# Query and key rows through a DRAM scratch, a fourth set of gated activations, and start-up work moved between engines

**Profile.** One profiled execution on the slowest core, in us unless ns is written; L12 is line 12 of the kernel. 1 busy time (PEld: TensorE's weight loads), 2 busy tenths in 40 slices (PEclk: granted clock), 3 DMA queues, 4 the chain that ended last, 5 costly groups with the idle time before them and its releaser, 6 DMA issues.

```text
span 556.4 us, 10465 instructions
## 1 busy us (share of the span) xinstructions
PE 505.6 (91%) x3376; PEld 381.1 (68%) x3376; DVE 409.6 (74%) x1317; ACT 309.7 (56%) x936; POOL 283.5 (51%) x548
## 2 busy tenths in 40 slices
PE   3885678989989998999999899998999999999996
PEld 2652236757767686777777677775786788788884
DVE  6649577986688798878978995898978554745443
ACT  2139796438557677783786578576686612212110
POOL 8528351644456555465754446665545534434442
PEclk9987576979989999999999899999999999999999
DMA  8786530220021002113000130220000000000000
GB/s 245 150 100 111 192 109 2 59 57 1 25 66 27 21 3 75 39 26 92 21 3 0 47 90 3 58 60 1 20 3 2 2 0 20 1 20 0 2 19 20
DMA packets 39095, 24.91 MB, mean 45 GB/s; under 512 B 6272, under 2 KB 37760, under 8 KB 39040
## 3 DMA queue, kind: packets, MB, share of 16 engines
q1 hardware_dynamic: 35872, 21.30, 15.0%
q0 software_dynamic: 1440, 2.16, 1.5%
q10 hardware_dynamic: 1728, 0.79, 1.3%
HBM read 9.22 MB, written 2.10 MB: 20 GB/s over the span
## 4 chain that ended last, share of the span: by engine, by line
PE 51%; DVE 23%; ACT 7%; SPq 6%; issue 5%; POOL 3%; DMA 3%; ACTq 1%; POOLq 0%; DVEq 0%
PE ps L1179 9%; PE ps L1192 9%; PE ps L1102 6%; PE ps L1212 5%; DVE ps L875 5%; PE ps L1081 4%; PE ps L1204 3%; PE ps L1036 3%; PE ps L1205 3%; ACT prob L710 3%; ACT ps L688 2%; SPq L456 2%; PE ps L1124 2%; SPq L503 2%; PE ps L1063 2%
## 5 line engine op out<-in xcount | busy, mean ns | idle before, releaser
L688 ACT ACTIVATE ps<-ps,shift 128x256 f32<-128x256 f32 (+3 forms) x256 | 128.9, 512 | 44.8 <-DVE shift L875 44.0
L875 DVE CUSTOM_DVE_ANT_0 ps<-ps,masks 128x256 f32<-128x256 f32 (+3 forms) x256 | 119.3, 514 | 14.5 <-PE ps L1065 12.2
L710 ACT ACTIVATE prob<-ps 128x512 f32<-128x512 f32 x160 | 83.9, 626 | 13.3 <-PE ps L1081 13.3
L1192 PE MATMUL ps<-um,b 128*128 128x256 f32 x320 | 85.2, 390 | 3.3 <-DVE act L960 3.1
L1179 PE MATMUL ps<-h2T,w 128*128 128x256 f32 x352 | 85.1, 383 | 0.2 <-ACT ps L688 0.2
L633 POOL TENSOR_TENSOR gsum<-act,pickWT 128x256 f32<-128x256 f32 (+1 forms) x48 | 38.0, 792 | 90.8 <-DVE act L960 90.3
L948 DVE SCALAR_TENSOR_TENSOR sil<-sil,ps 128x256 f32<-128x256 f32 (+1 forms) x96 | 39.8, 416 | 55.2 <-ACT sil L765 30.8
L1179 PEld LDWEIGHTS ps<-h2T,w 128*128 128x128 f32 x352 | 64.4, 190 | 10.8 <-issue 1.4
L885 DVE TENSOR_SCALAR prob<-prob 128x1536 f32<-128x1536 f32 (+1 forms) x48 | 52.6, 1107 | 24.9 <-POOL prob L607 16.8
L607 POOL TENSOR_SCALAR_AFFINE_SELECT prob<-prob 128x512 f32<-128x512 f32 x64 | 45.5, 729 | 49.6 <-ACT prob L710 49.5
L1192 PEld LDWEIGHTS ps<-um,b 128*128 128x128 f32 x320 | 57.9, 192 | 13.1 <-DVE um L941 2.4
(11 more groups left out here) (150 smaller groups left out, 888.6 us busy)
## 6 DMA issues: line engine op xcount, KB each, us to landing
QA<-qk_p SPq DMA_DIRECT2D x96, 64.0 KB, 2.6
KA<-qk_p SPq DMA_DIRECT2D x84, 64.0 KB, 2.6
result<-xs SPq DMA_DIRECT2D x8, 256.0 KB, 2.1
xs<-in_x SPq DMA_DIRECT2D x1, 1536.0 KB, 8.3
w<-in_w13T SPq DMA_DIRECT2D x1, 1408.0 KB, 7.4
prob<-in_wmod POOLq DMA_DIRECT2D x1, 1024.0 KB, 10.1
KA<-qk_p ACTq DMA_DIRECT2D x12, 64.0 KB, 6.0
QA<-lse_t SPq DMA_DIRECT2D x48, 4.0 KB, 1.7
```

What stands on the lines that cost most here:

```text
L688: last = activation(scores, scores, ACT.Exp, scale=-1.0, bias=shift[:, s % 2, h, blk % 2:blk % 2 + 1], accum_out=zsum[:, s % 2, h, blk % 2 ...
L710: activation(prob_of(s, g)[:, at * 512:(at + 1) * 512], bank_of("p2", s, i), ACT.Exp).then_inc(sem["p2_exp"], 1)
L875: last = nc.vector.tensor_tensor_reduce(out=scores, in0=scores, in1=qmask[:, S - wide:S], scale=-1.0, scalar=3.3e38, op0=ALU.add, op1=ALU. ...
L1192: last = mm(dst[:, j * HS:(j + 1) * HS], b13[:, c0 + j * P:c0 + (j + 1) * P], um[:, s % 2, 2 * slot + j, :], start=False, stop=True, skip_ ...
```

**Starting point.**

| what | value |
|---|---|
| median of 3 runs | 556.32 us (554.88 to 556.72) |
| the profiled execution's own time | 558.21 us |
| its span in the profile | 556.4 us |
| PE busy | 505.6 us (91%) |
| DVE busy | 409.6 us (74%) |
| ACT busy | 309.7 us (56%) |
| POOL busy | 283.5 us (51%) |
| mean granted TensorE clock | 0.951 of full speed |
| DMA, mean over the span | 45 GB/s |

**Computes.**

```python
mod = (silu(c) @ wmod).reshape(B, 6, 1, -1)
sa, ca, ga, sb, cb, gb = (mod[:, i] for i in range(6))   # ga, gb kept at least 0.25 from zero
h = layernorm(x) * (1 + ca) + sa
q, k, v = split(h @ in_proj.T + in_proj_bias)            # 16 heads
scores = q @ k.T / 4 + rel * slopes                      # causal
attn = maximum(softmax(scores), 1e-10)
x = x + ga * ((attn @ v) @ out_w.T + out_b)
h = layernorm(x) * (1 + cb) + sb
top_w, top_i = top_k(h @ gate_w.T, 2)                    # softmax of top_w gives we
for expert e:
    h1 = h @ w1.T + h @ A1.T @ B1.T * 2
    h3 = h @ w3.T + h @ A3.T @ B3.T * 2
    act = silu(h1) * h3
    acc += we * (act @ w2.T + act @ A2.T @ B2.T * 2)
x = x + gb * acc
```

**Change tried.** Queries and keys are no longer regrouped from SBUF to SBUF: all three parts of a tile are written to a scratch in DRAM by one DMA (`write`, and `write_k` for the first keys), and read back as rows, the queries by six DMAs as before and the keys by three in place of six. The three DMAs that place a logarithm row group become one, issued by ACT in place of SP. The feed-forward weights, `b_o` and `gate_w` are loaded in one place, `load 3`. The first part of `wmod` is loaded by ACT's queue. V is set to zero by DVE at the start, and the sum of V's blocks uses one tile. `NTURN` goes from 3 to 4. The matmuls that spread the gate rows over the partitions are planned after the ninth of the twelve first-pass score tiles of step 0, and other aims and costs of the plan are changed.

```diff
-    NTURN = 3
+    NTURN = 4
...
-        FIRST, PACE_A, FIRST_F, PACE_F, AHEAD = 24.3, (15.0, 25.2), 76.0, 9.72, 23.6
+        FIRST, PACE_A, FIRST_F, PACE_F, AHEAD = 26.8, (15.0, 25.2), 75.8, 9.57, 23.1
...
-            step("pe", "gwide", b, cost=0.86, aim=FIRST - 4 + b, after=[("grows",)], take=True)
+            step("pe", "gwide", b, cost=0.86, aim=FIRST + 10 + b, after=[("grows",), ("p1", 0, 8)], take=True)
...
+        scratch = nc.dram_tensor("qk_scratch", (NQK, 2, 3, P, HS), BF16, kind="Internal").ap()
...
-            for row, part in enumerate(PARTS_K):
-                queue.dma_start(KA[row * DH:(row + 1) * DH, keys_of(s // 2, s % 2), n * HK:(n + 1) * HK, :],
-                                qk_p[:, KT + n, part, :]).then_inc(sem[f"{landed}_{n}"], 16)
+            for row, many in K_RUNS:
+                queue.dma_start(KA[row * DH:(row + many) * DH, keys_of(s // 2, s % 2), n * HK:(n + 1) * HK, :],
+                                scratch[KT + n, s % 2, 0:many].rearrange("c (d h) q -> (c d) h q", d=DH)).then_inc(sem[f"{landed}_{n}"], 16)
...
+                elif kind == "write":
+                    s, n = key
+                    need("qk_split", 2 * s + n + 1)
+                    need(f"rows_landed_{n}", rows_landed(s - 2))
+                    for t in PAIRS[n][:1 if s == 0 else 2]:
+                        sp.dma_start(scratch[t, s % 2].rearrange("c p q -> p c q"), qk_p[:, t]).then_inc(sem[f"parts_out_{n}"], 16)
                 elif kind == "regroup":
                     s, n = key
-                    need("qk_split", 2 * s + n + 1)
+                    heads = slice(n * HK, (n + 1) * HK)
+                    sp.wait_ge(sem[f"parts_out_{n}"], 16 + 32 * s)
...
-                    for row, part in enumerate(PARTS_Q):
-                        sp.dma_start(QA[row * DH:(row + 1) * DH, s % 2, n * HK:(n + 1) * HK, :],
-                                     qk_p[:, n, part, :]).then_inc(sem[f"rows_landed_{n}"], 16)
+                    for row, many, part in Q_RUNS:
+                        for i in range(many):
+                            sp.dma_start(QA[(row + i) * DH:(row + i + 1) * DH, s % 2, heads, :],
+                                         scratch[n, s % 2, part].rearrange("(d h) q -> d h q", d=DH)).then_inc(sem[f"rows_landed_{n}"], 16)
...
-                elif kind == "lrow":
-                    s, k = key
-                    need("lse_evac", octet(s, k))
-                    for i in range(3):
-                        sp.dma_start(QA[R_NORM + i:R_NORM + i + 1, s % 2, k * HK:(k + 1) * HK, :].rearrange("o h (i q) -> o (h i) q", q=P),
-                                     lse_t[i * LC:(i + 1) * LC, :]).then_inc(sem["lse_landed"], 16)
...
-            load(wmod_s[:, :, 0:2 * D], wmod_v[:, :, 0:2 * D], "wmod_in")
-            nc.gpsimd.memset(V[:], 0.0).then_inc(sem["zero_done"], 1)
...
+            act.dma_start(wmod_s[:, :, 0:2 * D], wmod.rearrange("(k p) n -> p k n", p=P)[:, :, 0:2 * D]).then_inc(sem["wmod_in"], 16)
...
+                elif kind == "write_k":
+                    n, = key
+                    need("qk_split", n + 1)
+                    act.dma_start(scratch[KT + n, 0].rearrange("c p q -> p c q"), qk_p[:, KT + n]).then_inc(sem[f"keys_out_{n}"], 16)
                 elif kind == "regroup_k":
                     n, = key
-                    need("qk_split", n + 1)
+                    act.wait_ge(sem[f"keys_out_{n}"], 16)
                     rows_of_keys(act, 0, n, "first_keys_landed")
...
+                elif kind == "lrow":
+                    s, k = key
+                    need("lse_evac", octet(s, k))
+                    act.dma_start(QA[R_NORM:R_NORM + 3, s % 2, k * HK:(k + 1) * HK, :], lse_t[:]).then_inc(sem["lse_landed"], 16)
...
+            nc.vector.memset(V[:], 0.0).then_inc(sem["v_zero"], 1)
```

More of the change, by code:

```diff
@@ L119, in adaln_block @@
     K_RUNS = ((0, 3), (3, 2), (5, 1))
-    PARTS_Q = [part for _, many, part in Q_RUNS for _ in range(many)]
-    PARTS_K = [part for _, many in K_RUNS for part in range(many)]
+    Q_DMAS = sum(many for _, many, _ in Q_RUNS)
     def p1_units(u, g):
@@ L165, in rows_landed @@
     def rows_landed(s):
-        return 16 * (len(PARTS_Q) * (s + 1) + len(PARTS_K) * s)
+        return 16 * (Q_DMAS * (s + 1) + len(K_RUNS) * s)
     def octet(s, k):
@@ L176, in timetable @@
     def timetable():
-        FIRST, PACE_A, FIRST_F, PACE_F, AHEAD = 24.3, (15.0, 25.2), 76.0, 9.72, 23.6
-        SHIFT = dict(down_t=19, share=10, p2=-4, h1T=7, down_o=14, lse=-6, hi=-4, xhat2=-1, max=-1, pickT=5, h2=1, lora0=1, u=12, lcopy=-2, log=19, v=4, v_sb=-4, x1=-1, pick=-1, gw1=2, split=16, um1=2, lora1=4, qk=-2, exp2=-9, g1=-2, t1=-4, att=-6, t0=-2, weigh=4, s1=-14, lrow=-16, mask=-4, floor=1, logit=-1, regroup=-2, write=8, gw0=4, top=3, exp1=1, xhat1=4)
+        FIRST, PACE_A, FIRST_F, PACE_F, AHEAD = 26.8, (15.0, 25.2), 75.8, 9.57, 23.1
+        SHIFT = dict(down_t=27, share=10, p2=-12, h1T=7, down_o=22, lse=-11, hi=-4, xhat2=7, max=1, pickT=3, h2=-3, lora0=1, u=12, lcopy=-2, log=19, v=4, v_sb=-4, x1=-5, pick=-1, gw1=2, split=14, um1=2, lora1=4, exp2=-17, g1=-2, att=-7, t0=-2, weigh=2, s1=-14, lrow=-23, mask=-12, floor=2, logit=-1, regroup=6, write=8, gw0=4, top=3, xhat1=3, s0=4, pv=1, lset=-8, floor_d=-4, h1=-7, b2=16, result=-4, zinv=-8)
         t = Timetable(8, SHIFT)
         step = t.step
-        t.arrivals = {("in", n): at for n, at in dict(x=4.5, x2=8.5, wqkv=12.5, wmod=7.2, wmod_rest=17.0, rows=14.0).items()}
+        t.arrivals = {("in", n): at for n, at in dict(x=3.7, x2=8.5, wqkv=12.9, wmod=7.2, wmod_rest=17.0, rows=14.0).items()}
         start = [FIRST]
@@ L186, in timetable @@
             start.append(start[-1] + PACE_A[o // 2 % 2])
-        step("pe", "mod", 0, cost=4.5, aim=0, after=[("in", "wmod")], take=True)
+        step("pe", "mod", 0, cost=3.6, aim=0, after=[("in", "wmod")], take=True)
         step("dve", "modt", 0, cost=0.4, aim=1, after=[("mod", 0)], gives=("mod", 0))
-        step("pe", "mod", 1, cost=3.6, aim=FIRST - 6, after=[("in", "wmod_rest")], take=True)
+        step("pe", "mod", 1, cost=2.0, aim=FIRST - 6, after=[("in", "wmod_rest"), ("h1T", 1)], take=True)
         step("dve", "modt", 1, cost=0.4, aim=FIRST - 5, after=[("mod", 1)], gives=("mod", 1))
@@ L194, in timetable @@
         step("dve", "slopes", cost=3.2, aim=12, after=[("modt", 0)])
-        step("pool", "slope_rows", cost=8.0, aim=14, after=[("slopes",)], lag=3.0)
-        step("sp", "load", 1, cost=1.5, aim=12, lag=6.0)
-        step("pool", "load", 2, cost=4.5, aim=FIRST + 1, after=[("regroup", 0, 1)], lag=4.0)
+        step("pool", "slope_rows", cost=7.2, aim=14, after=[("slopes",)], lag=3.0)
+        step("pool", "load", 2, cost=4.2, aim=FIRST + 1, after=[("lse", 0, 1)], lag=4.0)
         step("sp", "load", 3, cost=4.0, aim=FIRST + 12, after=[("regroup", 1, 1)], lag=10.0)
@@ L201, in timetable @@
         for b in range(B):
-            step("pe", "gwide", b, cost=0.86, aim=FIRST - 4 + b, after=[("grows",)], take=True)
-            step("act", "gates", b, cost=0.5, aim=FIRST - 4 + b, after=[("gwide", b)], gives=("gwide", b))
+            step("pe", "gwide", b, cost=0.86, aim=FIRST + 10 + b, after=[("grows",), ("p1", 0, 8)], take=True)
+            step("act", "gates", b, cost=0.5, aim=FIRST + 10 + b, after=[("gwide", b)], gives=("gwide", b))
         for n, (first, many) in enumerate(LN1_BLOCKS):
@@ L207, in timetable @@
             step("act", "seed1", n, cost=0.15, aim=aim, after=[("stat", n)])
-            step("dve", "rstd1", n, cost=1.7, aim=aim, after=[("seed1", n)])
+            step("dve", "rstd1", n, cost=1.7, aim=aim, after=[("seed1", n), n == 1 and ("modt", 0)])
         for s in range(NST):
@@ L221, in timetable @@
                 step("pe", "qk", s, n, cost=1.75, aim=ahead + n, after=[("h1", s), ("in", "wqkv")], take=True)
-                step("act", "hi", s, n, cost=0.75, aim=ahead + n, after=[("qk", s, n), s and ("regroup", s - 1, n), s == 1 and ("regroup_k", n)])
+                step("act", "hi", s, n, cost=0.75, aim=ahead + n, after=[("qk", s, n), s and ("write", s - 1, n), s == 1 and ("write_k", n)])
                 step("dve", "split", s, n, cost=1.8, aim=ahead + n, after=[("hi", s, n)], gives=("qk", s, n))
                 if s == 0:
-                    step("act", "regroup_k", n, cost=3.0, aim=ahead + n, after=[("split", s, n)], lag=3.0)
-                step("sp", "regroup", s, n, cost=3.0 if s == 0 else 6.0, aim=ahead + n, after=[("split", s, n), s > 1 and ("p2", s - 2, N2[u] * (n + 1) // 2 - 1)], lag=3.0)
+                    step("act", "write_k", n, cost=0.8, aim=ahead + n, after=[("split", s, n)], lag=2.5)
+                step("sp", "write", s, n, cost=0.8 if s == 0 else 1.6, aim=ahead + n, after=[("split", s, n), s == 1 and ("regroup", 0, 1), s > 1 and ("regroup", s - 2, n)], lag=2.5)
+                if s == 0:
```

(47 more changed lines are left out.)

7 lines of the change are left out of this document (3 added, 4 removed).

**Effect.** The kernel now needs 1.1% more time.

The changed kernel took 561.19 us (median of 5 runs, 560.07 to 568.01) against 555.21 us for the kernel before on the same chip: a ratio of 1.0111, with a 95% interval of 1.0067 to 1.0155. It is slower, by 1.1% and clear of the noise; the forecast was 547 us, between 538 and 555.

The account below looks back on a forecast made before the run. It took TensorE to bound the kernel once feed-forward work has begun, and the start-up to set the time before. Gains of 4 + 5 + 1 = 10 us off 556.3 gave 546, stated as 547 us, between 538 and 555.

Parts of the forecast that it names:

- Scores move up, net gain 4 us.: Start-up: fewer key DMAs on ScalarE free most of 7.8 us, DRAM trip costs 4 us; net gain about 4 us.
- Logarithm rows 5 us earlier.: Start-up: issued by ScalarE at once, landing in 4.5 us, the rows arrive at about 60 us, not 65.04: 5 us.
- The time follows the first attention step.: Whole kernel: start-up sets the time before feed-forward work, so time follows the moment the first attention step ends.
- The fourth set of activations, 1 us.: Later stretches: takes away some of the 5 us of idle time per 100 us, a gain of 1 us.
- The way to the other side, 560 us.: Scratch round trip delays every step's rows, or TensorE waits mid-kernel, 1 us per eight steps: 560 us; slower 0.11.
- two named gains: Start-up: 4 us from the scores moving up and 5 us from the logarithm rows landing earlier.

Follow-up runs that it names:

- the plan's old numbers: The changed kernel with the start times, paces and table of shifts of the kernel before, all else as changed: 561.83 us, ratio 1.0087.
- the second profile of the changed kernel: Profile from a rerun of the changed kernel with no edit, as its first profile was of its longest run: 562.00 us, ratio 1.0088.

**Why the prediction was wrong.**

The forecast was 547 us; the changed kernel took 561.19 us, 1.1% more than before. The main cause is a step that the diff moved and to which the prediction gave no term: eight matmuls that spread the gate rows over the partitions, put between the score tiles of step 0, where TensorE had fallen to half clock. There they took 7.16 us, against 3.96 us ahead of the scores. With these matmuls put back ahead of the scores, the ratio fell from 1.0088 (1.0061 to 1.0115) to 1.0011 (0.9988 to 1.0033), which is nearly all of the loss. The traces show where it lies: with every matmul counted at its time at full clock, the changed kernel lost 4.4 us more than the kernel before up to the first feed-forward matmul, while TensorE was idle as long (29.74 against 29.46 us). So nearly all of it was lost to the clock, whose longest stretch at half speed went from 27.3 to 37.5 us, and 3.2 us of it are these eight matmuls' own longer time.

Two limits belong to this. Putting the matmuls back also changed the plan's order of other steps near the start, and their share wasn't separated. And in a kernel whose weights were held back the same move gained nothing (560.55 against 560.04 us): 3.2 us less were lost up to the first feed-forward matmul and 3.8 us more behind it.

**Scores move up, net gain 4 us.** They moved up by more: the first scores came at 33.43 us in place of 39.32, and the trip through DRAM cost about what was put down for it (the first write landed 3.53 us after its issue, against 4 us). The step that failed is that this lead would last to the logarithms. These were transposed at 55.89 us, 1.1 us later than before. On the way ScalarE waited 3.63 us for VectorE, which was splitting the next step's queries and keys, and spent 4.2 us at the gates, copying them and waiting for the matmuls that spread them. VectorE's part was 1.9 us longer than the same two instructions take elsewhere, while GpSimd was adding V's blocks beside it. That the hold at the gates by itself costs time isn't shown: with the plan's old numbers the gate matmuls ran among the scores as well, and the logarithms were transposed at 51.45 us.

**Logarithm rows 5 us earlier.** Two things were wrong. In the kernel before, the rows did not sit behind SyncE's regrouping, whose last DMA was issued by 53.43 us, before the logarithms were transposed; they sat behind the issue of the feed-forward weights, from 53.48 to 59.19 us. And the size of a landing was wrong: the 4.5 us had been read from rows issued at 60.50 us, 4 us before the last of the weights landed (64.55 us). ScalarE issued them at 57.25 us, nearly 6 us before that moment (63.06 us), and they landed after 7.49 us, at 64.74 us: 0.3 us earlier than before, and in both kernels shortly after the last of the weights. The Trainium skill, page "DMA: Bandwidth & Descriptors", section "Queues, rings and completion order", says that SyncE and ScalarE have rings on the same 16 DMA engines, and that a completion count is written only after all earlier writes of that engine, across its queues. The traces don't decide between this rule and plain sharing: with the plan's old numbers the rows landed at 59.78 us, ahead of weights that were issued before them and landed at 60.02 us and later.

That the rows can come earlier, and what it is worth, was seen with the gates put back, the weights held until the rows had landed and the rest of x issued ahead of them: the second pass began at 57.15 us, the first feed-forward matmul at 95.32 us, and the kernel took 552.72 us, ratio 0.9952 (0.9915 to 0.9988). Against the kernel with the gates alone put back (ratio 1.0011), in which every engine but SyncE has the same order, that is about 0.6%, or 3.3 us in place of 5. Its median clock was higher too, 0.963 against 0.953, and which part of the gain came by the clock wasn't separated.

**The time follows the first attention step.** Only in part. With the weights held back and the rest of x behind them, the first feed-forward matmul came at 99.97 us, and with the gates put back as well at 96.83 us, against 103.31 us; the times were 560.04 and 560.55 us. The changed kernel shows the same from the other side: its first feed-forward matmul came as early as before (103.31 against 103.35 us), with TensorE busy for as long (73.56 against 73.89 us), but at a clock of 0.75 against 0.80 and with 389 matmuls done in place of 437. The 48 that were missing had to be done later. And the order of what comes later has a price of its own. Between the first feed-forward matmul and the end, idle time and clock took 23.3 us before, 23.5 us in the changed kernel, 26.2 us with weights held and gates back, and 28.1 us with the plan's old numbers, which had done the most work by its first feed-forward matmul and was no faster (ratio 1.0087).

**The clock.** The prediction quoted a clock of 0.61 in the start-up and took it as given. It moved with the change. Over whole runs its median was 0.947 and 0.942 in the changed kernel (5 and 9 runs), 0.951 and 0.956 before (28 and 14 runs), and 0.953 with the gates put back. Counting each matmul at its time at full clock, the second profile of the changed kernel (span 561.0 us) lost 3.3 us more to the clock than the kernel before (556.4 us) and 1.4 us more to idle time.

**The fourth set of activations, 1 us.** Nothing was seen of it: from 300 to 400 us TensorE was busy for 94.98 us before and for 92.66 and 95.08 us in two profiles of the changed kernel. It wasn't tested alone.

**The way to the other side, 560 us.** Its number came near by luck. It had TensorE waiting in the middle, 1 us for each of eight steps, which from 556.3 us gives 564 us and not 560; after the first feed-forward matmul TensorE was idle for 22.4 us in the second profile of the changed kernel against 21.3 us before, 1.1 us more and not 8.

The chance of 0.82 for faster rested on two named gains. Both could be had in part; what was missing was a term for the work that the diff moved into the freed stretch, and for the transfers that are in flight when the rows are issued.

Still open is why the order after the first feed-forward matmul leaves TensorE 26.0 us idle in the 552.72 us kernel (457.5 less 431.5 us), against 21.3 us before (453.05 less 431.76 us).

**What to carry to other kernels.**

When a change frees a queue or a stretch of an engine, look for what moves into it: read every moved step of the diff as a cost at its new place, at the clock that the trace grants there. When a landing time is read from a trace, read with it what else was in flight. An early milestone is worth only the TensorE work done by then, so compare the windows up to it by matmuls done and clock, not by its time alone; and compare the rest of the span as well, since an edit that gains ahead of the milestone can lose as much behind it. And when a transfer is held back, see what else stands behind it in the same queue and what the plan makes of that: with the rest of x behind the weights the same two edits gave 560.55 us, with it ahead of them 552.72 us.

**What the runs showed of the hardware.**

Half clock doubled the time of a stream of matmuls, in both forms looked at. The gate matmuls (four rows, 512 columns, f32) took 7.16 us for eight and 3.78 us for four at half clock, so each further one took 0.85 us; at full clock they took 2.84 us for six and 1.12 us for two, or 0.43 us for each further one. The bf16 score matmuls took 1.67 us for nine at half clock and 1.70 us for eighteen of the same mix at full clock. Single records hide this, as successive ones overlap: a score matmul of 256 columns shows 0.39 to 0.42 us at half clock and 0.27 us at full clock, while such matmuls start 0.21 and 0.11 us apart.

A small transfer on an otherwise empty queue can take twice its time or more when another queue is busy: the logarithm rows, alone on ScalarE's queue, took 7.49 us to land with the weights in flight on SyncE's, and less than 3.7 us with the weights held back (issued at 53.5 us, in use by 57.15 us).

VectorE's splitting slows beside GpSimd. Its cast took 0.43 us and its subtraction 0.69 us wherever no GpSimd instruction ran beside them in the eight traces; beside GpSimd's adding of V's blocks they took 1.43 and 1.63 us in the changed kernel. Not every GpSimd instruction slows them: some ran beside one at 0.43 and 0.69 us.
